# The second FFN product by two levels of the seven-product algorithm, with its outer sums made in the first phase

**Profile.** One profiled execution on the slowest core, in us unless ns is written; L12 is line 12 of the kernel. 1 busy time (PEld: TensorE's weight loads), 2 busy tenths in 40 slices (PEclk: granted clock), 3 DMA queues, 4 the chain that ended last, 5 costly groups with the idle time before them and its releaser, 6 DMA issues.

```text
span 4802.6 us, 79007 instructions; the slowest of 8 cores (4762.8 to 4802.6 us)
## 1 busy us (share of the span) xinstructions
PE 4603.7 (96%) x24386; PEld 2201.5 (46%) x24659; DVE 2522.4 (53%) x4993; ACT 1475.8 (31%) x3502; POOL 551.2 (11%) x687
## 2 busy tenths in 40 slices
PE   6999999998999999998999999999999999999999
PEld 3444444443444444443555555544444444444444
DVE  5533333333433333334656565646776676776776
ACT  4333444442333333334766666630000000000000
POOL 1100000000000000000000000001210220220210
PEclk9999999999999999998999999999999999999999
DMA  9756676668989888866466666686667767677654
GB/s 218 176 139 157 149 170 158 162 159 222 199 184 195 196 193 202 197 189 228 126 195 195 206 196 195 189 281 242 212 222 244 252 227 246 221 257 250 227 208 173
DMA packets 421216, 967.10 MB, mean 201 GB/s; under 512 B 27024, under 2 KB 220112, under 8 KB 410832
## 3 DMA queue, kind: packets, MB, share of 16 engines
q1 hardware_dynamic: 232672, 606.52, 38.8%
q0 software_dynamic: 155072, 254.85, 25.7%
q10 hardware_dynamic: 33072, 100.67, 6.0%
HBM read 785.77 MB, written 278.92 MB: 222 GB/s over the span
## 4 chain that ended last, share of the span: by engine, by line
PE 87%; DMA 7%; issue 2%; DVE 2%; ACT 1%; SPq 1%; POOL 0%; ACTq 0%; DVEq 0%; POOLq 0%
PE ps L593 37%; PE ps L636 32%; PE ps L674 9%; PE ps L658 2%; PE ps L718 2%; PE ps L665 2%; PE ps L740 2%; DMA w2raw<-w 1%; DMA wraw<-w 1%; DMA wraw<-wr_d 1%; DMA wraw<-wq 1%; ACT pT_sb L1189 1%; PE ps L697 1%; DMA w2s<-w2sum 1%; DMA ring<-wt 1%
## 5 line engine op out<-in xcount | busy, mean ns | idle before, releaser
L636 PE MATMUL ps<-ring,hS 128*128 128x512 bf16 x5017 | 1104.7, 379 | 5.5
L636 PEld LDWEIGHTS ps<-ring,hS 128*128 128x128 bf16 x5120 | 501.0, 98 | 604.1
L1049 DVE SCALAR_TENSOR_TENSOR acc<-ps,gcol,acc 128x512 f32<-128x512 f32 x704 | 521.0, 747 | 320.1 <-PE ps L636 316.0
L593 PE MATMUL ps<-xr,wraw 128*128 128x512 f16 x2688 | 646.0, 384 | 36.6 <-DMA wraw<-wr_d 14.6
L593 PE MATMUL ps<-xT,wsum 128*128 128x512 f16 x2688 | 615.8, 382 | 9.0 <-ACT m1c L1105 5.4
L593 PE MATMUL ps<-xr,wsum 128*128 128x512 f16 x2688 | 607.6, 379 | 0.0
L860 DVE TENSOR_TENSOR ps<-ps,m1c 128x512 f32<-128x512 f32 x168 | 117.5, 699 | 882.8 <-PE ps L593 882.6
L674 PE MATMUL ps<-ring,qT 128*128 128x512 bf16 x1960 | 467.0, 380 | 11.9 <-DMA ring<-wt 4.3
L636 PE MATMUL ps<-ring,hT 128*128 128x512 bf16 x2006 | 453.7, 379 | 2.4 <-issue 0.5
L593 PEld LDWEIGHTS ps<-xr,wraw 128*128 128x128 bf16 x2688 | 264.4, 99 | 363.7 <-issue 55.2
L593 PEld LDWEIGHTS ps<-xT,wsum 128*128 128x128 bf16 x2688 | 264.0, 99 | 336.2 <-issue 27.9
(11 more groups left out here) (117 smaller groups left out, 4296.3 us busy)
## 6 DMA issues: line engine op xcount, KB each, us to landing
ring<-w2s SPq DMA_DIRECT2D x448, 512.0 KB, 4.7
ring<-wt SPq DMA_DIRECT2D x208, 512.0 KB, 7.5
h_d<-hst SPq DMA_DIRECT2D x128, 512.0 KB, 6.4
wraw<-wr_d POOLq DMA_DIRECT2D x122, 512.0 KB, 7.7
hT<-h_d ACTq DMA_DIRECT2D x15, 4096.0 KB, 24.9
wr_d<-wraw SPq DMA_DIRECT2D x42, 1024.0 KB, 10.9
w2s<-w2sum SPq DMA_DIRECT2D x32, 1280.0 KB, 11.4
wraw<-w POOLq DMA_DIRECT2D x64, 512.0 KB, 13.9
```

The lines of the kernel that those rows point to most:

```text
L593: i = e.matmul(f1_bank(p, m)[:], w, moving[m][:, :, c, :], start=(c == 0 and m in (1, 5, 2)), stop=(c == 7), skip_group_check=m in (6, 7, ...
L636: i = e.matmul(ps_f[k][:], a[:, c, s * 128:(s + 1) * 128], ring2[tile % RS][:, c % 4, :], start=(c == 0 and m not in (6, 7) and not bias), ...
L1049: ins = e.scalar_tensor_tensor(out, ps, g[:, r:r + 1], out, ALU.mult, ALU.add)
```

**Old kernel.**

| | before |
|---|---|
| median of 3 runs | 4,791.5 us (4,789.0 to 4,815.2) |
| profiled execution, its own time | 4,804.1 us |
| its span, slowest core | 4,802.6 us (other cores from 4,762.8) |
| granted TensorE clock, mean of a core | 0.988 to 0.993 |
| PE busy | 4,603.7 us, 96% |
| DVE busy | 2,522.4 us, 53% |
| ACT busy | 1,475.8 us, 31% |
| POOL busy | 551.2 us, 11% |
| DMA moved | 967.1 MB, 201 GB/s |

**Computes.**

```python
xn = layernorm(x)                                   # x: (16, 2048, 2048) f32
# attention: 16 heads, window 128, first 16 keys kept
q = xn @ Wq; kv = xn @ Wkv; k = kv @ Wk; v = kv @ Wv
att = softmax(masked(q @ k.T * scale)) @ v @ Wo
# FFN with a router: DFF = 8192; K is half of 4096, so all 2048 rows of a batch are selected
score = xn @ router_weight + router_bias[0]
h = gelu_tanh(xn @ w1 + b1)                         # (.., 2048) @ (2048, 8192)
ffn = xn + sigmoid(score) * (h @ w2 + b2)           # (.., 8192) @ (8192, 2048)
out = x + att + ffn
```

**Modification.** The second FFN product gets a second level. Two token blocks are taken together, so an outer product has a side of 2,048 rows, 1,024 columns and half of the contraction; each of the seven outer products is made by seven inner products, in two groups (halves of its contraction). There are 2 x 7 x 2 = 28 groups of 7 x 32 matmuls. The outer sums of the activated rows are made by VectorE in the first phase and stored with them (seven tiles instead of four), those of w2 as before but from f32 rows, with two casts on ScalarE. The inner level uses the form with eight sums of operands, four on each side, made on chip by VectorE out of 1 MB operands; products are partly chained in PSUM banks. Two accumulators are used in turn; three outer results are saved to DRAM and added back by GpSimd. The gate is applied by ScalarE when an output quarter is complete, and by VectorE only in the last outer product.

```diff
--- before.py
+++ after.py
...
-W2_ID = {6: 0, 7: 1, 4: 2, 3: 3, 1: 4, 2: 5, 5: 6}
-F2_ORDER = [4, 7, 3, 1, 6, 2, 5]
-F2_USES = {4: 1, 7: 1, 3: 2, 1: 1, 6: 1, 2: 2, 5: 2}
-NG = 4 * NFB
+
+
+H_ID = {1: 0, 3: 1, 4: 2, 5: 3, 2: 4, 6: 5, 7: 6}
+OUTER = [5, 3, 2, 4, 1, 7, 6]
+INNER = [1, 2, 5, 6, 7, 3, 4]
+NA = len(OUTER)
+NR = NFB // 2
+NG = NR * NA * 2
...
-        self.w2_at = {W2_FIRST + 5 * u // 2: u for u in range(32)}
+        self.w2_at = {W2_FIRST + 5 * u // 4: u for u in range(64)}
...
-    w2s_d = nc.dram_tensor("w2s", [4, 7, 2, 2, 128, 4, 512], BF16).ap()
+    w2s_d = nc.dram_tensor("w2s", [7, 2, 2, 2, 128, 8, 512], BF16).ap()
     xnT_d = nc.dram_tensor("xnT_d", [4, 128, 2, 4, 8, 128], F16).ap()
-    h_d = nc.dram_tensor("h_d", [NFB, 32, 128, 2048], BF16).ap()
+    h_d = nc.dram_tensor("h_d", [NFB, 32, 128, 7, 512], BF16).ap()
...
+    acc_d = nc.dram_tensor("acc_d", [3, 2, 128, 4, 2, 512], F32).ap()
...
-    acc = A("acc", [128, 4, FS, 512], F32, o_z)
-    hS = [A("hS%d" % j, [128, 8, 512], BF16, o_z + 65536 + 8192 * j) for j in range(2)]
-    ring2 = [A("ring2_%d" % j, [128, 4, 512], BF16, o_z + 81920 + 4096 * j) for j in range(RS)]
-    hT = [A("hT0", [128, 8, 2, 2, 512], BF16, o_z + 169984),
-          A("hT1", [128, 8, 2, 2, 512], BF16, o_z + 131072)]
-    base2 = [A("base2_%d" % j, [128, 2, 256], F32, o_s + 2048 * j) for j in range(3)]
+    acc = [A("acc%d" % j, [128, 2, 4, 2, 512], F32, o_z + 32768 * j) for j in range(2)]
+    hop = [A("hop%d" % j, [128, 8, 512], BF16,
+             o_z + (169984 + 8192 * j if j < 4 else 65536 + 8192 * (j - 4))) for j in range(6)]
+    wop = [A("wop%d" % j, [128, 8, 512], BF16, o_z + 81920 + 8192 * j) for j in range(6)]
+    b2row = A("b2row", [1, 2, 2, 512], BF16, o_z + 131072)
+    fin = [A("fin%d" % j, [128, 2, 512], F32, o_z + 139264 + 4096 * j) for j in range(2)]
+    side = [A("side%d" % j, [128, 2, 512], F32, o_z + 147456 + 4096 * j) for j in range(4)]
...
+    def f2_done(G, m, s):
+        return 28 * G + 4 * INNER.index(m) + s + 1
+
+    QUAD = {1: (0, 0), 2: (0, 0), 5: (1, 1), 6: (0, 1), 7: (1, 1), 3: (0, 1), 4: (1, 0)}
+    FIRST_TOUCH = (1, 5, 6, 4)
+
+    S_AT = {("S", 1): 1, ("T", 1): 2, ("S", 2): 3, ("T", 2): 4,
+            ("S", 3): 5, ("T", 3): 6, ("S", 4): 7, ("T", 4): 8}
+
+    def sums_made(G, kind, i):
...
+    h_slot, w_slot = [], []
+    for G in range(NG):
+        if G == 0:
+            a = {"11": 0, "12": 1, "21": 2, "22": 3, "S1": 4, "S2": 5}
+            b = {"11": 0, "21": 1, "12": 2, "22": 3, "T1": 4, "T2": 5}
+        else:
+            a, b = h_slot[-1], w_slot[-1]
+            a = {"11": a["S1"], "12": a["11"], "21": a["S2"], "22": a["21"],
+                 "S1": a["12"], "S2": a["22"]}
+            b = {"11": b["11"], "21": b["T1"], "12": b["T2"], "22": b["12"],
+                 "T1": b["22"], "T2": b["21"]}
+        h_slot.append(a)
+        w_slot.append(b)
...
+        def ffn2(G, m):
+            r, p, g = G // (2 * NA), G // 2 % NA, G % 2
+            a = {1: h_op(G, "11"), 2: h_op(G, "12"), 5: h_op(G, "S1"), 6: h_op(G, "S2"),
+                 7: h_op(G, "21"), 3: h_op(G, "12"), 4: h_op(G, "22")}[m]
+            w = {1: w_op(G, "11"), 2: w_op(G, "21"), 5: w_op(G, "T1"), 6: w_op(G, "T2"),
+                 7: w_op(G, "12"), 3: w_op(G, "22"), 4: w_op(G, "21")}[m]
+            behind = {1: (G - 1, 4), 2: (G - 1, 3), 5: (G, 2), 6: (G, 1), 7: (G, 6), 3: (G, 5),
+                      4: (G, 7)}[m]
+            j = {4: 0, 3: 1}.get(OUTER[p])
+            beta = {2: 0, 4: 0, 5: 1}.get(m)
+            bias = g == 0 and j is not None and beta is not None
+            fresh = m in (1, 2, 5)
...
+                if behind[0] >= 0:
+                    e.wait_ge(v_f2, f2_done(*behind, s))
...
                 for c in range(8):
-                    tile = f2_tile(G, st, D, c // 4)
-                    if s == 0 and c % 4 == 0:
-                        e.wait_ge(l_ring2[tile % RS], 16 * (tile // RS + 1))
-                    i = e.matmul(ps_f[k][:], a[:, c, s * 128:(s + 1) * 128],
-                                 ring2[tile % RS][:, c % 4, :],
-                                 start=(c == 0 and m not in (6, 7) and not bias), stop=(c == 7),
-                                 skip_group_check=m in (6, 7))
+                    i = e.matmul(ps_f[k][:], a[:, c, s * 128:(s + 1) * 128], w[:, c, :],
+                                 start=(c == 0 and fresh and not bias), stop=(c == 7),
+                                 skip_group_check=not fresh)
                 i.then_inc(t_f2, 1)
...
         def w2_sums(u):
-            x, out = w2raw[u % 2], w2sum
-            e.wait_ge(l_w2[u % 2], 16 * (u // 2 + 1))
-            if u > 0:
-                e.wait_ge(st_w2sum, 16 * u)
+            x, out = w2raw[u % 2], w2sum[u % 2]
+            e.wait_ge(l_w2[u % 2], 32 * (u // 2 + 1))
+            if u >= 2:
+                e.wait_ge(st_w2s[u % 2], 16 * (u // 2))
             else:
                 e.wait_ge(a_xn, NT)
-            e.tensor_tensor(out[:, 0:2], x[:, :, :, 0, :], x[:, :, :, 1, :],
-                            ALU.add).then_inc(v_w2, 1)
-            e.tensor_tensor(out[:, 2:4].rearrange("q j l n -> q l j n"), x[:, 1], x[:, 0],
-                            ALU.subtract).then_inc(v_w2, 1)
-            e.tensor_tensor(out[:, 4], x[:, 0, :, 0, :], x[:, 1, :, 1, :],
-                            ALU.add).then_inc(v_w2, 1)
+            e.tensor_tensor(out[:, 5:7], x[:, :, 0], x[:, :, 1], ALU.add).then_inc(v_w2, 1)
+            e.tensor_tensor(out[:, 0], x[:, 0, 0], x[:, 1, 1], ALU.add).then_inc(v_w2, 1)
+            e.tensor_tensor(out[:, 2], x[:, 0, 1], x[:, 1, 1], ALU.subtract).then_inc(v_w2, 1)
+            e.tensor_tensor(out[:, 3], x[:, 1, 0], x[:, 0, 0], ALU.subtract).then_inc(v_w2, 1)
+
+        def hidden_sums(p):
+            if F.pos[p][1] < G_H:
+                return
+            e.wait_ge(a_f1, f1_copied(p, A21))
+            h, x = hs[p % 2], hx[p % 2]
+            a11, a22, a12, a21 = h[:, H_ID[3]], h[:, H_ID[4]], x[:, 0], x[:, 1]
+            e.tensor_tensor(h[:, H_ID[5]:H_ID[2] + 1], h[:, H_ID[3]:H_ID[4] + 1], x[:],
+                            ALU.add).then_inc(v_h, 1)
+            e.tensor_tensor(h[:, H_ID[1]], a11, a22, ALU.add).then_inc(v_h, 1)
+            e.tensor_tensor(h[:, H_ID[6]], a21, a11, ALU.subtract).then_inc(v_h, 1)
+            e.tensor_tensor(h[:, H_ID[7]], a12, a22, ALU.subtract).then_inc(v_h, 1)
...
+            if p > 0:
+                hidden_sums(p - 1)
...
+        def h_sum(G, i):
+            a = {q: h_op(G, q) for q in ("11", "12", "21", "22", "S1", "S2")}
+            if i == 1:
+                e.wait_ge(l_h["21"], 16 * (G + 1))
+                e.wait_ge(l_h["22"], 16 * (G + 1))
+                if G == 0:
                     e.wait_ge(t_d, len(P.units))
-                i = e.tensor_tensor(out, a12, a22, ALU.subtract)
-            elif m == 1:
-                if G > 0:
-                    e.wait_ge(t_f2, f2_done(G - 1, F2_ORDER.index(2), 7))
-                i = e.tensor_tensor(out, a11, a22, ALU.add)
-            elif m == 6:
-                e.wait_ge(t_f2, f2_done(G, F2_ORDER.index(7), 7))
-                i = e.tensor_tensor(out, a21, a11, ALU.subtract)
-            elif m == 2:
-                e.wait_ge(t_f2, f2_done(G, F2_ORDER.index(1), 7))
-                i = e.tensor_tensor(out, a21, a22, ALU.add)
-            else:
-                e.wait_ge(t_f2, f2_done(G, F2_ORDER.index(6), 7))
-                i = e.tensor_tensor(out, a11, a12, ALU.add)
-            i.then_inc(v_S, 1)
-
-        def add_product(G, st, k):
-            m = F2_ORDER[st]
-            fb, Q, D, s = G // 4, G % 4, k // 4, k % 4
-            e.wait_ge(t_f2, f2_done(G, st, k))
-            if st > 0:
-                e.wait_ge(v_f2, f2_added(G, st - 1, k))
+                x = e.tensor_tensor(a["S1"][:], a["21"][:], a["22"][:], ALU.add)
+            elif i == 2:
+                e.wait_ge(l_h["11"], 16 * (G + 1))
+                e.wait_ge(v_S, sums_made(G, "S", 1))
+                x = e.tensor_tensor(a["S2"][:], a["S1"][:], a["11"][:], ALU.subtract)
+            elif i == 3:
+                x = e.tensor_tensor(a["21"][:], a["11"][:], a["21"][:], ALU.subtract)
+            else:
+                e.wait_ge(t_f2, f2_done(G, 2, 3))
+                e.wait_ge(v_S, sums_made(G, "S", 2))
+                x = e.tensor_tensor(a["12"][:], a["12"][:], a["S2"][:], ALU.subtract)
+            x.then_inc(v_S, 1)
...
+        def w_sum(G, i):
+            b = {q: w_op(G, q) for q in ("11", "12", "21", "22", "T1", "T2")}
+            if i == 1:
+                e.wait_ge(l_w2op["11"], 16 * (G + 1))
+                e.wait_ge(l_w2op["12"], 16 * (G + 1))
+                x = e.tensor_tensor(b["T1"][:], b["12"][:], b["11"][:], ALU.subtract)
+            elif i == 2:
+                e.wait_ge(l_w2op["22"], 16 * (G + 1))
+                e.wait_ge(v_S, sums_made(G, "T", 1))
```

(136 more changed lines are left out.)

**Outcome.** Slower: a run takes 5.7% more time than it did.

| | before | changed |
|---|---|---|
| ratio to before, 95% interval | 1 | 1.0569 [1.0493, 1.0644] |
| time | 4,789 to 4,815 us | 5,071 and 5,072 us |
| first phase ends, over the cores | 2,178 to 2,213 us | 2,406 to 2,422 us |
| last stage, from its first matmul to the end | 1,583 us | 1,553 to 1,573 us |

The change makes the kernel 5.7% slower, some 273 us, where 4,670 us was forecast. Executions in which the chip granted some cores a lower clock are left out of the times, and since cores 2, 3, 6 and 7 had such a clock (0.81 to 0.85) early in the profiled execution of the changed kernel, and cores 0, 1, 4 and 5 (0.80 to 0.88) in its last stage, the table takes each part from the other four cores.

What follows compares the result with a forecast made beforehand. The prediction took the kernel as bound by TensorE and summed 4,791 - 195 + 35 + 20 + 25 = 4,676 us; it predicted 4,670 us, range 4,605 to 4,775.

Steps and rivals of the forecast that it cites:

- 896 matmuls fewer, 195 us off the last stage: Second FFN product: 6,272 matmuls in 28 groups instead of 7,168, saving about 195 us, all on the path.
- 1 to 2 us lost in each group: Last stage: VectorE's fourth pair of sums is done only when m=7 wants its bank, losing 1 to 2 us per group.
- 35 + 20 us for VectorE and late operands in the last stage: Last stage: 35 us for VectorE's sums delaying bank-freeing additions; 20 us for late operands, the longer first load and the end.
- 25 us in the first phase: First phase: activated rows grow from 0.5 to 0.9 MB per 12.1 us position, DMA share already 0.86; 25 us added.
- The way to the other side: Last stage: VectorE's chain and late 1 KB loads make groups 57 us, not 48.6; 235 us more, about 4,870; slower 0.06.

**Why the prediction was wrong.**

The main cause of the measured 5.7% is where the seven tiles of w2 lie in DRAM: it costs about 161 us in the median of the cores and up to 234 us in the slowest. The changed kernel stores each row block of w2 as seven pieces of 1 KB in each partition, 8 MB apart; before they lay 2 MB apart. The mean piece then took 118.8 ns of a DMA engine instead of 64.8, the store of 896 KB landed in 21.0 us, and the 7 KB rows of the activated rows that went out beside it took 396 ns. With nothing changed but the distance, 1 MB instead of 8, the piece took 51.1 ns, the row 285 ns, the first phase ended at 2,253 us instead of 2,414 in the median of the cores, and the kernel took 1.0082 of the time before instead of 1.0569: 4.9%, about 234 us (5,071 us against 4,851 to 4,873 by the times themselves). The kernel before differs in more than the distance, so its 64.8 ns is no measurement of 2 MB alone. It was not mainly the bytes: with w2 cast to bf16 by its load, 33 MB less written, the pieces took 123.8 ns and the time was 5,020 us. Nor was it the size of the pieces, since long rows ended the first phase no sooner than near pieces did. The Trainium skill ("DMA: Bandwidth & Descriptors", under "Latency and other measured facts") says that copies whose rows in DRAM lie a large power of two apart lose rate, down to half at 4 and 8 MiB. The runs agree in kind, 118.8 against 51.1 ns, although here it is the tiles of one store and not its partitions that lie so far apart.

Point by point:

- **896 matmuls fewer, 195 us off the last stage: right.** The last stage has 6,272 matmuls, an unhindered group takes 48.3 us (48.6 forecast), and in a kernel in which GpSimd adds, and its loads and the saves move, only 4 of 512 columns the stage took 1,383 us in the median of the cores instead of 1,583, 200 us less.
- **1 to 2 us lost in each group, as VectorE's sums stand in front of additions that free banks: wrong in mechanism.** In that same kernel, with all of VectorE's work in place, second groups take 48.3 us and lose nothing; eight sums at 2.28 us and 28 additions at 0.69 us fit. The time goes elsewhere.
- **35 + 20 us for VectorE and late operands in the last stage: mis-sized, 187 us.** This is one of the two steps that failed: beside the matmuls the prediction counted VectorE's own work and spare DMA share, and not what GpSimd and the side traffic do to both. With the tiles of w2 1 MB apart the stage took 1,570 us in the median of the cores; 67 us of it is GpSimd's additions, since it took 1,503 with 4 of 512 columns added. They hold VectorE's sums of two SBUF operands: one of 2.28 us lay for 11.95 us behind GpSimd's additions, and all eight sums of a group were at 2.28 to 2.29 us without them. The prediction priced these sums from rows in which GpSimd was busy 135 us of 700 and had no term for what GpSimd itself was given (112 additions of 128x1024). The Trainium skill ("SBUF — State Buffer", under "Who interferes with whom") says that a VectorE instruction with two SBUF inputs contends for a port with a GpSimd instruction that reads SBUF, and that the later of the two waits. The timeline agrees that one waits for the other in full, and a sum and an addition of 2.3 us took 4.4 to 4.5 us each where they met; but the sum of 11.95 us is recorded as begun 0.6 us before the first of the additions that it waited for. The other 120 us, 1,503 against 1,383, is traffic: saves of outer results, their loads and those of the attention part, beside hidden loads (the operands made of the activated rows) in 1 KB pieces. VectorE's first sum waited 114.7 us for hidden loads with it and 2.5 us without. The saves and the side loads were not cut one by one. The average share of the DMA engines, 0.69 in that stage, hides it, since the saves and side loads come together where an outer product ends: with GpSimd's additions and the traffic whole, the share was 0.90 and 0.98 in the 25 us before two of those waits ended.
- **25 us in the first phase: mis-sized, 217 us.** This is the other step that failed, and the dearer one. On the four cores that kept their clock in the profiled execution the phase ended at 2,414 us in the median instead of 2,197. The share of 0.86 was seen, and the added 0.4 MB for each position; that the new layout makes every stored piece of w2 dearer was not, since the prediction counted bytes and not addresses. That is 161 of the 217 us: with the tiles 1 MB apart the phase ended at 2,253 us, 56 us later than before the change. How that divides between the activated rows stored as seven tiles instead of four and the w2 work was not isolated.
- **The way to the other side named VectorE's chain and late 1 KB loads in every group, 235 us more.** The sign was right, the place was not: the last stage as a whole was 13 us shorter than before, 1,570 against 1,583, and the 217 us were lost in the first phase.

In the median of the cores the sum closes: 161 us come from the distance of the tiles and 56 us from the rest of the first phase; in the last stage 200 us are saved, and 67 + 120 us are given back. That is 204 us, and the median core took 4,975 and 4,992 us in the executions of 5,072 and 5,071 us, after 4,786 before: 189 and 206 us. The time of a kernel is that of its slowest core, though, and that core ended 97 and 79 us behind the median, 17 us before the change and 36 us with the tiles 1 MB apart. This makes up the rest of the 273 us. Those slowest cores had a granted clock of 0.956 and 0.950 where the fastest had 0.965 and 0.964; no trace shows these executions, and why the cores fell behind is open.

That ScalarE's work of applying the gate holds up the hidden loads which ScalarE issues behind it was a rival, and it fell as the main cause: issued by SyncE, the loads made VectorE wait 124 us instead of 67.8, and the last stage took 1,564 to 1,604 us instead of 1,556 to 1,573. The traces show it too: with GpSimd's additions short and the traffic whole, ScalarE began the issue of a group's third hidden load within 0.2 us of the moment when its buffer was free in all 27 groups, while single issues took up to 16.5 us and landings up to 32.4; with the traffic cut the longest were 0.7 and 18.9 us.

**What to carry to other kernels.**

Price a new DRAM layout by its addresses as well as by its bytes and pieces: before the order of dimensions is chosen, look how far apart the pieces of one store lie, and try the order that brings them nearer: here 8 MB was dear and 1 MB was not. When work moves from TensorE to additions and sums, put the sums of VectorE and the additions of GpSimd on one time line, since one beside the other can cost both; and take the DMA share at the place where saves, side loads and operand loads meet, not the mean of the stage.

**What the runs showed of the hardware.**

- The same 1 KB stores took 118.8 ns with their tiles 8 MB apart and 51.1 ns at 1 MB; in the kernel before, with another layout and tiles 2 MB apart, 64.8 ns. The slowness spreads to other stores in flight: 7 KB rows with an address pattern that had not changed went from 285 to 396 ns.
- A VectorE sum can lie behind several GpSimd additions in a row, not just one: 11.95 us over three whole additions of 2.35 us, with GpSimd's DMA issues between them, and 17.7 us for one of 2.28 us in the changed kernel. A record holds the wait too: where the two met, additions took 3.6 to 4.5 us instead of 2.35 and sums 4.42 us, which fits turns and not two slow instructions side by side.
- A DMA issue of ScalarE that takes 0.41 us stood for up to 14.5 us where saves, side loads and operand loads met, and for up to 16.5 us with GpSimd's additions short; with the traffic cut the longest took 0.7 us.
- A lower clock goes with the waits: TensorE's mean granted clock on core 1 was 0.95 in the last stage with the stalls, 0.97 with GpSimd's additions short and 1.00 with the traffic cut too; in the stretch of the first phase from 1,000 to 2,100 us it was 0.93 with the tiles 8 MB apart and 0.97 at 1 MB.
